# Giving up TensorE's filling matmuls in a fused four-layer graph network

### What is the reference?

```python
def reference(x, src, dst, ...):
    h = jnp.maximum(_layernorm(x), 0.0)
    x = x + _L0_gnn_ref(h, ...)     # per round: 3 relations + root product, then the gate below
    h = jnp.maximum(_layernorm(x), 0.0)
    x = x + _L1_gnn_ref(h, ...)     # gat_conv, relu, gat_conv
    h = jnp.maximum(_layernorm(x), 0.0)
    x = x + _L2_gnn_ref(h, ...)     # rgat_conv (4 heads), elu, rgat_conv (1 head)
    h = jnp.maximum(_layernorm(x), 0.0)
    x = x + _L3_gnn_ref(h, ...)     # typed product, messages, agg1, agg2, out, layer norm
    return x

# gate of a round
attn = sigmoid(hg[:, :, None, :] + qg[:, None, :, :])      # nodes x queries x 768
qi = einsum('bnlf,blf->bnf', attn, q)
alpha = sigmoid(h3 @ Wq[:, :F].T + qi @ Wq[:, F:].T + bq)

# an attention layer
h = x @ W;  e = leaky_relu(a_s[src] + a_d[dst])
alpha = exp(e - segment_max(e, dst)[dst]) / segment_sum(...)
out = segment_sum(alpha[:, None] * h[src], dst) + bias
```

### Which lines change?

The table WAITS, the helper that issues the fills and its calls in front of turned rows and turned weights are taken out, as are the 4 and 5 fills at each gate's end. No wait on a semaphore is changed, and nothing that the output is computed from.

```diff
-WAITS = {"T.b": 22, "T.gat1": 54, "T.gat2": 10, "T.rgat1": 14, "T.rgat2": 20, "T.m": 14,
-         "T.agg2": 10, "gat1.pt0": 15, "gat2.pt0": 15, "rgat1.pt0": 24, "rgat2.pt0": 34}
...
-            def keep_clock(name, place=None):
-
-
-                for _ in range(WAITS.get(name, 0)):
-                    pe.matmul(flat(job(name), HALF) if place is None else place, sel[:, 0, :], bias[:, 0:HALF], start=True, stop=True)
-
             def turn_rows(name):
 
                 open_job("T." + name)
-                keep_clock("T." + name)
                 for t in range(NT):
                     turn_tile(name, t)
...
-                def fill(times):
-
-                    for _ in range(times):
-                        pe.matmul(double(1)[:, 0:HALF], sel[:, 0, :], bias[:, 0:HALF], start=True, stop=True)
-
...
                     if n == B * SUMS - 1:
                         pe.wait_ge(sig_done, B * DOUBLES * (l + 1))
                         turn_tile(L_ + ".qi", 0)
-                        fill(4)
                     sum_queries(n)
-                fill(5)
                 turn_tile(L_ + ".qi", 1)
...
                     if heads == 1:
                         open_job(f"{name}.pt{h}")
-                        keep_clock(f"{name}.pt{h}")
-                    elif h == 0:
-                        keep_clock(f"{name}.pt{h}", ps[:, 7, 0:HALF])
-                    else:
+                    elif h:
                         wait_taken(pe, f"{name}.pt{h - 1}")
```

### Where does the old version spend its time?

The page is one execution under the profiler, slowest core; times in us unless marked ns, Lnnn a source line. Parts: engine busy times, 40 slices in busy tenths (PEclk is TensorE's granted clock), DMA queues, the critical chain, the costliest instruction groups (busy, mean ns, idle before and its releaser), DMA issues.

```text
span 1162.0 us, 16366 instructions
## 1 busy us (share of the span) xinstructions
PE 1054.0 (91%) x5988; PEld 839.8 (72%) x5988; DVE 772.5 (66%) x1096; ACT 554.6 (48%) x563; POOL 189.4 (16%) x183
## 2 busy tenths in 40 slices
PE   5779999899989999999978699999979998999995
PEld 3449997644569976444767497898669996666795
DVE  6997742799955427999674463644167657888455
ACT  2235433788834337888342253734223345555441
POOL 2340000000000000000000077830010005555000
PEclk9999999999999999999999999899989998999998
DMA  6407472644344626443431143035396667888340
GB/s 197 152 26 272 170 234 66 184 116 127 85 142 154 203 75 188 118 127 84 147 115 41 55 151 111 3 96 163 6 36 224 194 222 231 278 280 269 136 136 28
DMA packets 74819, 163.87 MB, mean 141 GB/s; under 512 B 26274, under 2 KB 32240, under 8 KB 74608
## 3 DMA queue, kind: packets, MB, share of 16 engines
q1 hardware_dynamic: 45472, 122.67, 34.5%
q0 software_dynamic: 8912, 33.96, 9.6%
q10 hardware_dynamic: 20368, 6.29, 4.1%
HBM read 151.75 MB, written 8.18 MB: 138 GB/s over the span
## 4 chain that ended last, share of the span: by engine, by line
PE 62%; DVE 26%; issue 4%; ACT 3%; DMA 2%; SPq 1%; ACTq 1%; POOL 1%; DVEq 0%; POOLq 0%
PE ps L1540 33%; DVE G L1183 12%; PE ps L1911 8%; DVE raw L1183 5%; PE ps L1611 3%; PE ps L1838 3%; PE ps L1683 3%; PE ps L1901 2%; PE ps L1778 2%; PE ps L1574 2%; PE ps L1601 2%; DVE wlo L1033 1%; DMA raw<-in_weights 1%; PE ps L1766 1%; ACT whi L753 1%
## 5 line engine op out<-in xcount | busy, mean ns | idle before, releaser
L1033 DVE TENSOR_TENSOR wlo<-raw,whi 128x1536 fp32r<-128x1536 f32 x108 | 189.5, 1759 | 148.7 <-ACT whi L753 147.7
L753 ACT ACTIVATE whi<-raw 128x1536 fp32r<-128x1536 f32 x108 | 160.5, 1488 | 201.0 <-PE ps L1540 179.1
L1540 PE MATMUL ps<-whi,thi 128*128 128x384 f32 x672 | 173.1, 338 | 5.1 <-ACT thi L764 2.9
L1540 PE MATMUL ps<-wlo,thi 128*128 128x384 f32 x672 | 171.3, 336 | 0.0
L1183 DVE TENSOR_TENSOR G<-G 128x1536 f32<-128x1536 f32 x88 | 148.8, 1756 | 0.8 <-DMA G<-in_L_gnn_query_embs 0.8
L1540 PE MATMUL ps<-whi,tlo 128*128 128x384 f32 x672 | 134.2, 334 | 0.0
L876 ACT ACTIVATE G<-ps 128x1536 f32<-128x1536 f32 x88 | 123.0, 1452 | 20.5 <-PE ps L1703 20.5
L1540 PEld LDWEIGHTS ps<-whi,thi 128*128 128x128 f32 x672 | 121.4, 189 | 8.4 <-issue 6.5
L1540 PEld LDWEIGHTS ps<-wlo,thi 128*128 128x128 f32 x672 | 122.0, 189 | 0.0
L1540 PEld LDWEIGHTS ps<-whi,tlo 128*128 128x128 f32 x672 | 118.1, 188 | 0.0
L1703 PEld LDWEIGHTS ps<-R 128*128 128x128 f32 x512 | 77.9, 188 | 55.2 <-issue 29.9
(11 more groups left out here) (224 smaller groups left out, 1370.1 us busy)
## 6 DMA issues: line engine op xcount, KB each, us to landing
raw<-in_weights SPq DMA_DIRECT2D x108, 768.0 KB, 4.4
G<-in_L_gnn_query_embs SPq DMA_DIRECT2D x64, 192.0 KB, 5.1
R<-qg_parts SPq DMA_DIRECT2D x32, 192.0 KB, 4.0
R<-hg_parts SPq DMA_DIRECT2D x24, 192.0 KB, 3.0
G<-slot_dst SPq DMA_DIRECT2D x23, 192.0 KB, 4.8
G<-in_edge_attr_T SPq DMA_DIRECT2D x22, 147.0 KB
G<-in_query_T SPq DMA_DIRECT2D x2, 768.0 KB, 5.1
qg_parts<-R ACTq DMA_DIRECT2D x2, 768.0 KB, 8.0
```

The lines of the kernel that those rows point to most:

```text
L753: act.activation(whi[:, p % PIECES], raw[:, p % PIECES], ACT.Copy).then_inc(w_hi, 1)
L1033: dve.tensor_tensor(wlo[:, p % PIECES], raw[:, p % PIECES], whi[:, p % PIECES], ALU.subtract).then_inc(w_lo, 1)
L1540: ins = pe.matmul(rows(j, t)[:, h, :], cols[:, t * P:(t + 1) * P], w[:, i, kk, h * HALF:(h + 1) * HALF], start=first, stop=last)
```

### How long did it take before?

| | before |
|---|---|
| median of 3 runs | 1170.71 us (1168.67 to 1171.79) |
| profiled execution: own time, span | 1163.95 us, 1162.0 us |
| mean granted TensorE clock | 0.977 of full speed |
| TensorE busy | 1054.0 us (91%) |
| VectorE busy, ScalarE busy | 772.5 us (66%), 554.6 us (48%) |
| chain that ended last, by engine | PE 62%, DVE 26%, issue 4%, ACT 3%, DMA 2% |
| fills of L1574 | 232, median 335 ns each from start to end, two overlapping; first at 342.7 us, last at 1135.0 us |

### What was expected?

TensorE waits for VectorE and ScalarE, then its transposes and products set the time, at the clock they start with. Seven blocks at 1.6 us, 11 us, less 1.5 us at the second GAT turn, give +9.5 us: 1180 us, range 1170 to 1190.

### Did it help?

Run time went up by 1.0%.

The kernel with the change takes 1180.26 us (median of 4 runs, 1179.74 to 1181.1) against 1170.01 us before (median of 4, 1168.67 to 1171.79). The ratio is 1.0104, 95% interval 1.007 to 1.0137: it is slower by about 1%.

The account below looks back on a forecast made before the run.

Parts of the forecast that it names:

- The removed busy time is not the gain: Whole kernel: about 250 fills, some 45 us of TensorE work, go, but nearly all inside waits that stay.
- the clock behind the wait is what matters: Work behind waits: the clock it starts with decides; read at the first RGAT turn, about 2.0 us lost.
- Seven blocks end within half a microsecond of the data: First GAT turn, four turned weights, second RGAT turn, agg2's turn: up to 2.0 us each, 1.6 taken, 11 us.
- The bound of 2.0 us: First RGAT turn: the 11.70 us behind a 4.77 us gap run at 0.83 of full speed; loses about 2.0 us.
- The second GAT turn is held up by its fills: Ten fills run 3.52 us at half clock behind the rows; without them gain about 3.5 - 2.0 = 1.5 us.
- The other blocks, already followed by idle time: Fills outside the seven blocks and the second GAT turn: idle time follows already, so removal costs nothing much.
- The sum, +9.5 us and 1180 us: Whole kernel: 11 us lost at seven blocks, 1.5 us gained at the second GAT turn; slower by over 0.3%, chance 0.75.
- The way to the other side: Clock stays up in short waits or slowness hides behind weights' splitting: some 4 us gained, about 1166.5 us; faster by over 0.3%: 0.09.

### Why was the prediction right in its time and wrong in two sizes?

The main cause of the loss: in front of the four blocks of turned attention weights TensorE now waits without work, its granted clock falls, and the turns, row broadcasts and sums behind the wait run at the lower of its two levels (1.2 instead of 2.4 GHz). A turn here is a group of transposes, and a row broadcast spreads one row of scores over all 128 rows of PSUM. The four stretches lose 3.45, 2.57, 4.70 and 2.62 us in the trace, 13.3 us together. With the fills put back in front of these four alone the kernel took 1168.31 us where the kernel before took 1166.98 on the same chip (ratio 1.0009, interval 0.998 to 1.0039); with the seven blocks in front of turned rows put back, and these four and the gates' fills left out, it took 1174.66 (ratio 1.0077, 1.0049 to 1.0104).

The Trainium skill, "TensorE: Matmul & The Clock Gate", Part 1 on the clock gate, says that the gate sets the clock by how busy TensorE has been lately, and its table has two rates, half and full. The traces agree on the two rates: twelve transposes take 1.47 to 1.51 us or 2.79 to 2.82 us, and values between come where the clock changes within the group. The Trainium skill, same page, "HAM oscillation", tells of a kernel that waits in front of each tile and starts each one cold. The trace agrees: this kernel after the change does that at its weights, with sixteen sums in 8.33 us instead of 5.40 behind a wait of 3.39 us.

Point by point:

- *The removed busy time is not the gain; the clock behind the wait is what matters.* This held. TensorE is busy 27.4 us less, and the kernel is 10 us slower.
- *Seven blocks end within half a microsecond of the data and cost up to 2.0 us each, 1.6 taken, 11 us in all.* This step was mis-sized, in both directions. One of the seven was misread: the 54 fills in front of the first GAT turn end 3.01 us before their rows come, so the clock fell there before the change too (the turn took 2.82 us before and 2.79 after), and leaving them out cost nothing (20.25 and 20.19 us to the scores; 19.49 us at best in a trace with the fills). The other six lost 13.3 us at the weights and 1.2 and 1.5 us at the second RGAT turn and agg2's turn, 16.0 us. The bound of 2.0 us was taken from a turn with a product behind it, where the 11.70 us behind the wait ran at 0.83 of full speed. Behind turned weights it did not hold: in the first RGAT round the stretch of 18.75 us behind the wait ran at 0.68 of full speed, with turns at 2.82 us and a row broadcast at 5.48 instead of 2.85 us.
- *The second GAT turn is held up by its fills and gives 1.5 us back.* The direction held, and the size was 2.9 us. I had subtracted 2.0 us for a turn at the low clock, but with the change the clock was up when the turn came (1.51 us for twelve transposes). The slow sums in front of it are not the reason: with only the four weights' blocks put back the sums ran fast (5.40 us) and the turn took 1.50 us all the same. With only these ten fills taken from the kernel before, that stretch took 19.54 us in the trace, against 21.96 and 21.98 us where the fills ran slowly (3.52 and 3.42 us) and 20.43 where they ran fast (2.00 us); the timed ratio of 0.9999 (0.9975 to 1.0024) shows no gain.
- *The other blocks, already followed by idle time, cost nothing much.* This held in front of the first RGAT turn, where the wait grew from 4.77 to 7.30 us and the twelve transposes took 2.82 and 2.79 us, and in front of the typed products, where it grew from 4.75 to 7.29 us and they took 2.82 and 2.79 us too. The fills at the gates' ends and in front of the first layer's second round were never left out alone; ahead of the first GAT turn no loss stands out of the scatter.
- *The sum, +9.5 us and 1180 us.* Measured are 1180.26 us and +10.25 us in the medians, +8 to +16 us by the interval, and 13.6 us in the traces from the first GAT turn on. That the sum came out near is in part luck. The four weights cost 6.9 us more than four times 1.6; the block that cost nothing, the larger gain at the second GAT turn and the two smaller losses took back 3.5 us of it; and the medians differ by 3.4 us less than the traces.
- *The way to the other side, no fall of the clock in waits this short.* The clock fell. After waits of 3.39 us and 5.19 us at the weights it stood at 0.63 and 0.68 in the work behind them. After the wait of 2.02 us in front of agg2's turn it was mixed: that last stretch took 27.88 us with the change and 26.30 us in the kernel with only the weights' blocks, with the same wait. Nor did the low clock hide behind the splitting of weights in front of the second RGAT round, where twelve transposes took 2.31 instead of 1.50 us and the stretch 1.2 us more.

### What carries over to other kernels?

Matmuls that only keep TensorE's clock up pay where they reach up to the data and where TensorE's own small work sets the time next: turns, broadcasts and sums here, 2.6 to 4.7 us in the traces for each of four blocks. They buy nothing when they end well ahead of the data (54 fills that end 3 us early, 0 us), and hold the work up when the data are there first (ten fills, 0.9 to 2.9 us in the traces, not seen in the times). How long a block lasts hangs on the clock that it gets itself: the same ten fills took 2.00 us in one trace and 3.52 in another, and the same 34 fills in front of the second RGAT round's weights took 6.19 us and ended 0.47 us ahead of the data, or took 7.78 us and held the turn up (61.5 and 62.4 us for the stretch). So read for each block when it ends against its data and what runs behind it; a loss measured behind one wait is no bound for another with other work behind it.

### What did the runs show of the hardware that was not expected?

The clock can fall while TensorE is busy. The busy time of a second trace of the kernel before, at the first RGAT round's row broadcast and its 24 fills, and behind them:

```profile
727.40:736.00 8.60, 8.60 (x38) 7.96 (x39) 5.75 (x11) 6.54 (x16) 6.77 (x7) 0.80 0.04 5
736.00:751.00 15.00, 12.55 (x74) 11.41 (x73) 9.78 (x22) 11.46 (x23) 11.95 (x11) 0.89 0.02 2
```

TensorE is busy in all 8.60 us, and the clock is granted at 0.80. The row broadcast still runs at full clock (2.83 us); the fall lies in the fills (6.00 us). What stood in front were scores and broadcasts that use 8 of the 128 columns or rows, with idle gaps of 0.59 and 0.50 us between them; whether these bring the fall about no run shows. The fills run through the low phase themselves, so that the first turn behind them takes 1.47 us. Nor does the same work always meet the same clock: through the 34 fills in front of the second RGAT round's weights it was 0.78 in the first trace of the kernel before, and 1.00 in that of the same kernel without the ten fills of the second GAT turn.

From the first GAT turn to the end two executions of the kernel before agree within 0.12 us (574.62 and 574.74), while that turn's start differs by 3.4 us (587.38 and 590.76). So stretches cut at the same instructions can show what whole times, which spread over 14 us here, can't. But two traces are few: in the other kernels' traces, stretches with the same instructions and fills as before came out up to 1.5 us shorter (20.43 instead of 21.96 us at the second GAT turn, where the clock was up), and the edges and agg1, which hold no fills but ten at their very end, took 279.33 to 283.34 us.
